# Reusing the pivots of the last counting pass for the inverse iteration, and joining the program's parts without clearing semaphores

**Profiler page.** The page is one execution under the profiler, slowest core; times in us unless marked ns, Lnnn a source line. Parts: engine busy times, 40 slices in busy tenths (PEclk is TensorE's granted clock), DMA queues, the critical chain, the costliest instruction groups (busy, mean ns, idle before and its releaser), DMA issues.

```text
span 1425.0 us, 23869 instructions
## 1 busy us (share of the span) xinstructions
PE 1057.1 (74%) x6161; PEld 867.2 (61%) x6161; DVE 1084.6 (76%) x5394; ACT 803.1 (56%) x2921; POOL 172.3 (12%) x466
## 2 busy tenths in 40 slices
PE   5777777777674720049988789988799888899875
PEld 4666666666553520036976667976568866679754
DVE  6888888888799999944576864577855768745777
ACT  3555555555431310016777857778667778667786
POOL 2111111111120000000111020111111110201111
PEclk9999999999995555569999899999999989999997
DMA  0000000000031410031000030000120000100001
GB/s 3 1 1 1 2 1 1 1 1 1 1 94 44 134 44 0 1 87 32 1 1 2 1 91 1 1 1 2 32 60 1 2 1 2 30 1 1 1 1 31
DMA packets 45237, 25.44 MB, mean 18 GB/s; under 512 B 1921, under 2 KB 44066, under 8 KB 45090
## 3 DMA queue, kind: packets, MB, share of 16 engines
q1 hardware_dynamic: 45090, 23.81, 6.0%
HBM read 15.42 MB, written 8.39 MB: 17 GB/s over the span
## 4 chain that ended last, share of the span: by engine, by line
PE 32%; DVE 12%; ACT 8%; issue 3%; POOL 1%; DMA 0%; DVEq 0%; POOLq 0%; ACTq 0%; SPq 0%
PE P L1116 11%; PE P L1064 6%; PE P L1124 6%; PE P L1069 2%; ACT x L1218 2%; ACT S L1286 2%; DVE stats L1325 2%; DVE S L1397 1%; PE P L1178 1%; DVE top L1402 1%; DVE t L1415 1%; PE P L1133 1%; PE P L1162 1%; POOL t L1052 1%; ACT t L1266 1%
## 5 line engine op out<-in xcount | busy, mean ns | idle before, releaser
L194 PE MATMUL productP<-M,ident_tail 128*128 128x127 f32 (+63 forms) x254 | 87.4, 441 | 71.1 <-DVE M L314 71.1
L1116 PE MATMUL P<-t,WihT 128*128 128x128 f32 (+1 forms) x832 | 119.4, 290 | 9.7 <-POOL t L1052 9.7
L1124 PE MATMUL P<-step_h,WhhT 128*128 128x128 f32 (+2 forms) x768 | 123.4, 304 | 0.0
L194 PEld LDWEIGHTS productP<-M,ident_tail 128*128 128x128 f32 x254 | 63.7, 312 | 94.9 <-DVE M L314 94.9
L1238 ACT ACTIVATE gate_i<-P,half_bias 128x128 f32<-128x128 f32 (+3 forms) x160 | 69.1, 432 | 88.0 <-PE P L1124 65.3
L1116 PEld LDWEIGHTS P<-t,WihT 128*128 128x128 f32 x832 | 109.9, 191 | 13.2 <-POOL t L1052 12.5
L1045 POOL TENSOR_TENSOR rstd<-variance,minus_half 128x4 f32<-128x4 f32 x64 | 64.5, 1007 | 434.8 <-DVE variance L1335 434.8
L1124 PEld LDWEIGHTS P<-step_h,WhhT 128*128 128x128 f32 x768 | 108.9, 191 | 4.4 <-DVE step_h L1368 0.6
L1355 DVE SCALAR_TENSOR_TENSOR gate_i<-gate_i,gate_g 128x128 f32<-128x128 f32 (+2 forms) x96 | 38.3, 399 | 84.5 <-ACT gate_g L1238 84.5
L191 PE MATMUL tailP<-ident_tail 128*128 128x128 f32 (+63 forms) x254 | 87.7, 443 | 19.7 <-DVE ident_tail L298 8.5
L1286 ACT ACTIVATE S<-S,ntop 128x128 f32<-128x128 f32 x256 | 98.6, 390 | 0.0
(11 more groups left out here) (341 smaller groups left out, 3033.5 us busy)
## 6 DMA issues: line engine op xcount, KB each, us to landing
x_here<-x SPq DMA_DIRECT2D x16, 256.0 KB, 3.0
feature_products<-made SPq DMA_DIRECT2D x16, 256.0 KB, 2.4
xin<-x SPq DMA_DIRECT2D x16, 256.0 KB, 2.9
xw<-feature_products SPq DMA_DIRECT2D x16, 256.0 KB, 3.3
out<-y SPq DMA_DIRECT2D x16, 256.0 KB, 2.3
W<-L_gnn_W SPq DMA_DIRECT2D x3, 64.0 KB
Wqkv<-L_gnn_W SPq DMA_DIRECT2D x1, 192.0 KB
Wg<-L_gnn_Wg SPq DMA_DIRECT2D x2, 64.0 KB
```

Of the source, the lines that this page charges most:

```text
L194: pe.matmul(productP[:, remaining], tails, M[:, remaining], start=True, stop=True).then_inc(product_ready, 1)
L1116: last = pe.matmul(place, c["WihT"][:, p - 1, gate * H:(gate + 1) * H], sources(s, p, t), start=bank not in fresh, stop=not t, skip_group_ ...
L1124: last = pe.matmul(gate_place(s, p, t, gate), c["WhhT"][:, p - 1, gate * H:(gate + 1) * H], step_h[s][:, 0:G * windows(p)], start=False, s ...
```

**Old kernel.**

- median of 3 runs: 1429.48 us (1427.61 to 1433.07)
- profiled execution: 1426.69 us, span 1425.0 us
- VectorE busy: 1084.6 us (76%)
- TensorE busy: 1057.1 us (74%), weight loads 867.2 us (61%)
- ScalarE busy: 803.1 us (56%)
- GpSimd busy: 172.3 us (12%)
- TensorE's granted clock, 0:410 us: 1.00
- 430:510 us: 0.53 to 0.59
- 510:630 us: 0.50
- 632.30:660 us: 1.00
- TensorE busy in 410:510 us, in 510:598 us: 63.31 us, 0.60 us

**Reference program.**

```python
deg = jnp.sum(A, axis=0) + jnp.sum(A, axis=1) - jnp.diagonal(A)
d_inv_sqrt = jnp.where(deg > 0, jax.lax.rsqrt(deg), 0.0)
L_norm = d_inv_sqrt[:, None] * (jnp.diag(deg) - A) * d_inv_sqrt[None, :]
_, U = jnp.linalg.eigh(L_norm)                    # A: 128 x 128
agg = jnp.einsum('mn,bnd->bmd', U.T, features)    # features: 64 x 128 x 128
h = jax.nn.relu(agg @ W1 + b1)
x = _layernorm(x + jnp.einsum('nm,bmd->bnd', U, h @ W2 + b2))
...
# three more layers, each with a residual and a layer norm:
# two graph convolutions with LSTMs over windows of 1 to 4; graph attention;
# masked attention with 4 heads
```

**Change tried.** The last counting pass keeps its pivots in q. VectorE picks, in each partition, the shift whose index is the final count (at least 1), by adding -1e38 to the others and taking a maximum over the 16 shifts; the result replaces the pivots of a separate factorisation. The twist is always at index 63, where the pass from above and the pass from below meet, so scans run over one half each, and there are three inverse steps in place of two. The gain of the twist is the spacing of the shifts instead of the twist's pivot. Besides, GpSimd raises the degrees to the power -1/2 before it builds the block masks; the blocks that clear semaphores are gone; the loads of the weights, of the first two groups for the products and of the first residual inputs are issued in part one, right behind the load of the adjacency, and those of the first products at the end of part two. The tiles of these loads are allocated for both parts; their PSUM banks as before.

```diff
-SOLVES = 2
+SOLVES = 3
...
             sp.dma_start(A[:], adj_dram).then_inc(adj_in, 16)
+            for begin in fetch:
+                begin(sp)
...
             t.wait()
             nc.gpsimd.memset(col(EXPONENT), -0.5).then_inc(masks_ready, 1)
+            pool.wait_ge(deg_base, 1)
+            nc.gpsimd.tensor_tensor(col(DI), col(DEG), col(EXPONENT), ALU.pow).then_inc(deg_root, 1)
             for level in range(1, LEVELS):
                 size = 1 << level
...
-
-            pool.wait_ge(deg_base, 1)
-            nc.gpsimd.tensor_tensor(col(DI), col(DEG), col(EXPONENT), ALU.pow).then_inc(deg_root, 1)
...
         def _(sp):
-            load(sp)
             transfer(sp)
+            first_inputs(sp)
...
-            t.step(V.scalar_tensor_tensor(col(MID), col(H), 0.5 * (SHIFTS + 1), col(LO), ALU.mult, ALU.add))
-            t.step(V.tensor_scalar(a[:], D[:], col(MID), None, ALU.subtract))
-
-            down.done(V.tensor_copy(Dd[:, 0:1], a[:, 0:1]))
-            up.done(V.tensor_copy(Du[:, N - 1:N], a[:, N - 1:N]))
-            down.wait()
-            for i in range(1, N):
-                j = N - 1 - i
-                down.done(V.reciprocal(Rd[:, i - 1:i], Dd[:, i - 1:i]))
-                up.wait()
-                up.done(V.reciprocal(Ru[:, j + 1:j + 2], Du[:, j + 1:j + 2]))
-                down.wait()
-                down.done(V.scalar_tensor_tensor(Dd[:, i:i + 1], Rd[:, i - 1:i], nE2[:, i - 1:i], a[:, i:i + 1], ALU.mult, ALU.add))
-                up.wait()
-                up.done(V.scalar_tensor_tensor(Du[:, j:j + 1], Ru[:, j + 1:j + 2], nE2[:, j:j + 1], a[:, j:j + 1], ALU.mult, ALU.add))
-                down.wait()
-            up.wait()
-
-            t.done(V.tensor_scalar(Rd[:, 0:N - 1], Rd[:, 0:N - 1], 1.0e12, None, ALU.min))
-            t.done(V.tensor_scalar(Ru[:, 1:N], Ru[:, 1:N], 1.0e12, None, ALU.min))
-            t.step(V.tensor_tensor(gam[:], Dd[:], Du[:], ALU.add))
-            t.step(V.tensor_tensor(gam[:], gam[:], a[:], ALU.subtract))
-
-            t.step(V.scalar_tensor_tensor(Y[:], gam[:], -1.0, gam[:], ALU.mult, ALU.min))
-            t.step(V.reduce_max(col(TOP), Y[:], AX_X))
-            t.step(V.scalar_tensor_tensor(inner[:], Y[:], col(TOP), rank[:], ALU.is_ge, ALU.mult))
-            t.step(V.reduce_max(col(TOP2), inner[:], AX_X))
-            t.step(V.tensor_scalar(hit[:], inner[:], col(TOP2), None, ALU.is_equal))
-            t.done(V.tensor_tensor_scan(upto[:], ones[:], hit[:], 0.0, ALU.mult, ALU.add))
-            t.step(V.tensor_tensor_reduce(out=ahead[:], in0=gam[:], in1=hit[:], scale=1.0, scalar=0.0, op0=ALU.mult,
-                                          op1=ALU.add, accum_out=col(PIVOT)))
-            t.done(V.tensor_scalar(gam[:], upto[:], -1.0, 1.0, ALU.mult, ALU.add))
-            t.step(V.tensor_tensor(Ru[:, 1:N], Ru[:, 1:N], upto[:, 0:N - 1], ALU.mult))
-            t.step(V.tensor_tensor(Rd[:], Rd[:], gam[:], ALU.mult))
-            t.done(V.scalar_tensor_tensor(G[:, 1:N], Ru[:, 1:N], -1.0, E[:, 0:N - 1], ALU.mult, ALU.mult))
-            t.done(V.scalar_tensor_tensor(F[:, 1:N + 1], Rd[:], -1.0, E[:], ALU.mult, ALU.mult))
-            t.step(V.tensor_tensor(scale[:], Rd[:], Ru[:], ALU.add))
-            t.done(V.scalar_tensor_tensor(scale[:], scale[:], col(PIVOT), hit[:], ALU.mult, ALU.add))
-            t.done(V.tensor_tensor_scan(reversed_columns(ahead[:], N), reversed_columns(F[:, 1:N + 1], N),
-                                        reversed_columns(hit[:], N), 0.0, ALU.mult, ALU.add))
-            t.step(V.tensor_tensor_scan(behind[:], G[:, 0:N], hit[:], 0.0, ALU.mult, ALU.add))
-            t.step(V.tensor_tensor(Y[:], ahead[:], behind[:], ALU.add))
-            t.step(V.tensor_tensor(Y[:], Y[:], hit[:], ALU.subtract))
+            t.step(V.tensor_scalar(col(PICK), col(C), 1.0, None, ALU.max))
+            t.step(V.tensor_scalar(shift[:], frac[:], col(PICK), -1.0e38, ALU.not_equal, ALU.mult))
+            t.step(V.tensor_tensor(q[:], q[:], shift[:, None, :].to_broadcast([N, N, SHIFTS]), ALU.add))
+            t.step(V.reduce_max(gam[:], q[:], AX_X))
+            t.step(V.reciprocal(R[:], gam[:]))
+            t.done(V.tensor_scalar(R[:], R[:], 1.0e12, None, ALU.min))
+            t.step(V.tensor_scalar(col(SPACING), col(H), float(SHIFTS + 1), None, ALU.mult))
+            t.done(V.scalar_tensor_tensor(G[:, half:N], R[:, half:N], -1.0, E[:, half - 1:N - 1], ALU.mult, ALU.mult))
+            t.done(V.scalar_tensor_tensor(F[:, 1:half], R[:, 0:half - 1], -1.0, E[:, 0:half - 1], ALU.mult, ALU.mult))
+            t.step(V.tensor_scalar(scale[:], R[:], col(SPACING), None, ALU.mult))
+
+            def outwards(start):
+
+                t.done(V.tensor_tensor_scan(Y[:, half:N], G[:, half:N], start[:, half:N], start[:, half - 1:half],
+                                            ALU.mult, ALU.add))
+                t.step(V.tensor_tensor_scan(reversed_columns(Y[:, 0:half], half), reversed_columns(F[:, 1:half + 1], half),
+                                            reversed_columns(start[:, 0:half], half), 0.0, ALU.mult, ALU.add))
+
+            outwards(scale)
             for _ in range(SOLVES):
-                t.done(V.tensor_tensor_scan(ahead[:], F[:, 0:N], Y[:], 0.0, ALU.mult, ALU.add))
-                t.step(V.tensor_tensor_scan(reversed_columns(behind[:], N), reversed_columns(G[:, 1:N + 1], N),
-                                            reversed_columns(Y[:], N), 0.0, ALU.mult, ALU.add))
-                t.step(V.tensor_tensor(inner[:], ahead[:], behind[:], ALU.add))
-                t.step(V.tensor_tensor(inner[:], inner[:], Y[:], ALU.subtract))
+                t.step(V.tensor_tensor_scan(reversed_columns(inner[:, half:N], half), reversed_columns(G[:, half + 1:N + 1], half),
+                                            reversed_columns(Y[:, half:N], half), 0.0, ALU.mult, ALU.add))
+                t.step(V.scalar_tensor_tensor(Y[:, half - 1:half], inner[:, half:half + 1], G[:, half:half + 1],
+                                              Y[:, half - 1:half], ALU.mult, ALU.add))
+                t.step(V.tensor_tensor_scan(inner[:, 0:half], F[:, 0:half], Y[:, 0:half], 0.0, ALU.mult, ALU.add))
                 t.step(V.tensor_tensor(inner[:], inner[:], scale[:], ALU.mult))
-                t.done(V.tensor_tensor_scan(reversed_columns(ahead[:], N), reversed_columns(F[:, 1:N + 1], N),
-                                            reversed_columns(inner[:], N), 0.0, ALU.mult, ALU.add))
-                t.step(V.tensor_tensor_scan(behind[:], G[:, 0:N], inner[:], 0.0, ALU.mult, ALU.add))
-                t.step(V.tensor_tensor(Y[:], ahead[:], behind[:], ALU.add))
-                t.step(V.tensor_tensor(Y[:], Y[:], inner[:], ALU.subtract))
+                outwards(inner)
             t.wait()
...
         def _(sp):
             on = waiter(sp)[0]
-            for s in range(SLOTS):
-                sp.dma_start(xin[s][:], x4[0, s]).then_inc(x_in[s], 16)
-                sp.dma_start(xw[s][:], p4[0, s]).then_inc(x_in[s], 16)
             with sp.Fori(0, TRIPS - 1) as i:
...
-            def get(name):
-                used.append(stack.enter_context(nc.semaphore(name)))
-                return used[-1]
-            return get
-
-        used = []
-
-        def clear_semaphores():
-
-            with nc.Block() as block:
-                @block.gpsimd
-                def _(pool):
-                    for semaphore in used:
-                        pool.sem_clear(semaphore)
-            used.clear()
-
-        sb = sb_of(whole)
+            return lambda name: stack.enter_context(nc.semaphore(name))
+
...
+        def first_residuals(sp):
+            for s in range(SLOTS):
+                sp.dma_start(xin[s][:], by_slots(d["x"])[0, s]).then_inc(x_in[s], 16)
+
+        def first_products(sp):
+            for s in range(SLOTS):
+                sp.dma_start(xw[s][:], by_slots(products_dram)[0, s]).then_inc(x_in[s], 16)
+
...
+            constant_banks, load, *constants = load_constants(nc, c, held, sem, d, A, ident, ones)
+            product_banks, fetch, *products = feature_products(nc, held, sem, c, ident, d["x"], products_dram)
             with ExitStack() as part:
-                E, D = spectral_basis(nc, held, psum_of(part), sem_of(part), d["adj"], A, ident_tail, ones, reflectors, gains,
-                                      borders)
-                clear_semaphores()
+                E, D = spectral_basis(nc, held, psum_of(part), sem, d["adj"], A, ident_tail, ones, reflectors, gains,
+                                      borders, (load, fetch, first_residuals))
             with ExitStack() as part:
-                constants = load_constants(nc, c, sb_of(part), psum_of(part), sem_of(part), d, A, ident, ones)
-                products = feature_products(nc, sb_of(part), psum_of(part), sem_of(part), c, ident, d["x"], products_dram)
```

(85 more changed lines are left out.)

**Estimate beforehand.** VectorE alone was taken to set the time where the change acts, through one chain of dependent small operations. Gains 57.3 + 3.6 + 3.2 + 6.4 = 70.5 us take 1429.5 to 1359.0 us, range 1350 to 1369.

**Effect.** Run time went down by 5.3%.

The changed kernel takes 1353.34 us (median of 4 runs, 1352.59 to 1354.46) against 1429.2 us (1427.61 to 1433.07): a ratio of 0.9466, 95% interval 0.9446 to 0.9486, or 75.9 us less. The profiled execution took 1352.59 us, its span is 1350.9 us against 1425.0: 74.1 us less.

What follows compares the result with a forecast made beforehand.

Steps and rivals of the forecast that it cites:

- The factorisation and its successor: VectorE chain before the norm: 58.9 us factorisation removed, new total 14.5 us against 12.9 us; net gain 57.3 us.
- The power ahead of the masks: Kernel start: moving GpSimd's power ahead of the border masks removes about 3.6 of VectorE's 4.40 us wait.
- The first seam: VectorE's 5.06 us wait, before the squares of E, shrinks to about 2 us without semaphore clearing; gain 3.2 us.
- The second seam: First layer matmul waits 7.54 us for clearing, then a late load; about 1 us stays, gain 6.4 us.
- Loads under the reflections may slow them by a few us: Reflections: loads moved under them (weights, first inputs) may slow their start by a few us; not in the sum.
- The layers should only shift: Layers behind the second seam: they should only shift in time; no gain or loss was put in the sum.
- the four terms: Net factorisation gain 57.3, early power 3.6, first seam 3.2 and second seam 6.4 us, together 70.5 us.
- The other outcome, layers that run 150 us longer at the lower clock: Layers: 150 us longer at the 0.50 clock would give back 75 us, ending near 1434 us; slower given 0.01.

Runs made afterwards that it cites:

- two edits that made the chain before the layers 1.0 us and 2.9 us shorter: Changed kernel with VectorE's wait for GpSimd's tables split, 1354.41 us; the same split plus two inverse steps instead of three, 1354.29 us.

**Why the prediction was right.**

The forecast was 1359.0 us with 1350 to 1369; the time is 1353.34 us. The main cause of the 75.9 us is that the separate factorisation on VectorE is gone. It stood alone on the path: TensorE was busy for 0.60 us of the 88 us that end with it (510 to 598 us). With the eigenvector part alone changed the kernel took 1366.4 us against 1427.97, and with the old factorisation put back into the changed kernel 1412.53 us against 1353.34. In the trace the stretch from the last comparison to the norm fell from 77.55 to 18.66 us.

**The factorisation and its successor, forecast 57.3 us.** It measured 58.89 us. The removed part was read off the rows before (58.9 us). The new part was put at 14.5 us and took 13.1 (532.29 to 545.38 us): I had priced the pair of operations over 2,048 elements by the strided sum of 3.57 us, at 6 us together, and they took 2.29 us each. Both read contiguously; the counting sum, rewritten to read contiguously, took 2.29 us too. Three solves were put at 1.8 us each without a working of that price, and took 1.80 us each, 5.5 us in all. The small preparation was put at 2.5 us and took 2.4. A reciprocal of 128x128 was hidden in it; it took 0.95 us, where one of 128x1 took 0.16, about 6 ns for each further element, while the add took 2.29 us for 2,048, 1.1 ns each. The Trainium skill, VectorE: DVE Perf Modes, in its section on the fixed hardware budget, says that the reciprocal is an iterative divide with a repeat count of 8; the ratio here is 5 to 6, so the trace agrees in direction.

**The power ahead of the masks, forecast 3.6 us.** It measured 3.61 us at the first reflection. With the power put back behind the masks the kernel took 1358.19 us, and VectorE waited 4.4 us for it again, and the first matmul of the layers came 3.75 us later.

**The first seam, forecast 3.2 us.** It measured 3.19 us. With the clearing of semaphores put back VectorE waited 4.8 us there instead of 1.86.

**The second seam, forecast 6.4 us.** It measured 6.57 us. The clearing alone put back cost 2.95 us of it (1359.87 us with the clearing at both seams), late loads alone 3.42 us (1357.06 us): two waits in sequence, as the sum had them.

**Loads under the reflections may slow them by a few us.** They did not: the stretch of the reflections took 377.84 us against 377.69, and with weights and first groups loaded late again the time was 1353.51 us.

**The layers should only shift.** This step failed, in a small way: they took 798.73 us instead of 800.72, and the four terms, 72.3 us in the trace, became 74.1 us of span. The 2.0 us go with TensorE's clock. In the profiled execution of the kernel before it stood at the lower level, 1.2 of 2.4 GHz, for 8.2 us after the first matmul of the layers, in the changed kernel for 6.2 us. By the third addition of a bias, some 10 us on, this had made 0.8 us; 1.1 us more came between 109 and 180 us behind the first matmul, where the clock fell again (mean 0.91 before, 0.94 after). Nothing ties this to the change. The loads that were still under way at the start before (DMA share 0.43 against 0.01) are not the cause: with both seams and the loads as before and the new eigenvector part the layers took 798.62 us. With the old factorisation put back, so that TensorE was idle for the whole of it, the low time at the start was 6.2 us; with the old seams and the new eigenvector part, 6.2 us as well; and with a table wait shortened by 1 us in the changed kernel, 8.6 us. Over 14 profiled executions it goes from 5.8 to 8.9 us and the length of the layers rises with it, about 1.0 us for each (798.29 to 801.30 us). What decides when the clock rises is not settled: it differed among kernels whose seams are alike.

**The other outcome, layers that run 150 us longer at the lower clock.** It did not come: the mean granted clock of the layers was 0.95 before and 0.94 after.

The sum was 70.5 us and the medians differ by 75.9. Of the 5.4 us between them 1.6 are the overpriced new part, 2.0 the layers, and 1.8 come from the medians: that of the kernel before lies 2.5 us above its profiled execution (1429.2 against 1426.69 us), that of the changed kernel 0.75 us. So some 72 of the 75.9 us are the change's; the last two items were in no term, and could as well have gone the other way. The kernel before took 1424.16 to 1433.07 us from one execution to the next.

**What to carry to other kernels.**

A stretch in which one engine runs alone was worth its rows here (58.89 us in the trace): the time of removed work can be read from the timeline between the two operations that remain, and new work priced from operations of the same size and the same stride. Where the end of a part waits for several things, ask for each what would come next if it were gone; here clearing and loads stood in sequence and were both worth removing, while the early weight loads, which ended far ahead of their use in either case, were worth nothing. Below about 3 us of 1353 the gain of an edit has to be read from milestones in the trace (the same instruction in both kernels), since the moments at which the clock rises and falls moved the total by as much.

**What the hardware did that I had not expected.**

- TensorE's clock rose between 5.8 and 8.9 us after the first matmul of the layers, in kernels with the same instructions there, and two edits that made the chain before the layers 1.0 us and 2.9 us shorter showed no gain in the medians (1354.41 and 1354.29 us against 1353.34). The Trainium skill, TensorE: Matmul & The Clock Gate, section on what's actually happening, says that the number of matmuls at the lower clock differs between runs of the same kernel, with the phase of the clock gate at its start. No kernel was traced twice here, so no run shows that directly; over fourteen kernels with the same layers the low time differed by 3.1 us and their length by 3.0 us, which agrees with it.
- The clock's rise did not cost its own microseconds only. In each of the fourteen traces the clock fell again 109.2 us after it had risen, so a later rise moved the fall to other instructions, and the layers' length differed by about 1.0 us for each us of the first stretch, of which only 0.4 us lie in the stretch itself.
- Keeping TensorE busy with 59 extra matmuls up to 1.4 us before the transpose held the clock at 1.00 for the transpose, but it fell within the short products behind it and was at 0.50 when the layers began, and they had the longest low time of all, 8.9 us. With 44 extra matmuls TensorE was idle for 4.2 us before the transpose, and the transpose already ran at 0.50.
- Turning the layout of the counted signs moved the price of the stride and did not remove it: the strided sum over 128x2048 took 3.56 us and the contiguous 2.29, the contiguous comparison 1.23 us and the one with a strided write 2.41.
